# Key and value stage of a two-layer graph network: where the next block's values are split, and the order of its loads

**Profile.** How to read it: one execution, slowest core, us unless ns; L and a number is a source line. 1 busy time by engine, 2 the same in 40 slices (tenths; PEclk the granted TensorE clock), 3 DMA queues, 4 the chain that set the end, 5 groups by cost and what they waited for, 6 DMA issues and landing times. The chain is left out here.

```text
span 3220.6 us, 89412 instructions
## 1 busy us (share of the span) xinstructions
PE 3048.8 (95%) x29188; PEld 2389.7 (74%) x29188; DVE 2449.7 (76%) x4448; ACT 2074.5 (64%) x3270; POOL 267.5 (8%) x350
## 2 busy tenths in 40 slices
PE   7988599999999999999995979999999999999989
PEld 4445466666666666666643779999999999999944
DVE  3665788888888888888833788888888888888865
ACT  1454544544454444444414589999899999999765
POOL 0221000000000000000005320000000000000020
PEclk8999799999999999999997989999999999999989
DMA  4444313333333333333304231112115111111234
GB/s 147 153 155 108 69 62 79 78 81 81 79 85 85 85 85 85 85 85 85 72 16 127 69 106 48 51 54 60 57 47 189 49 51 47 51 54 54 77 140 154
DMA packets 205712, 268.98 MB, mean 84 GB/s; under 512 B 12192, under 2 KB 152736, under 8 KB 203232
## 3 DMA queue, kind: packets, MB, share of 16 engines
q1 hardware_dynamic: 195808, 224.37, 21.4%
q0 software_dynamic: 9728, 41.95, 7.4%
HBM read 271.20 MB, written 62.19 MB: 104 GB/s over the span
## 5 line engine op out<-in xcount | busy, mean ns | idle before, releaser
L1449 PE MATMUL psum<-x_parts,upper 128*128 128x195 bf16 x8192 | 1166.1, 248 | 16.0 <-DVE upper L1340 16.0
L1449 PE MATMUL psum<-x_parts,lower 128*128 128x130 f16 x8192 | 1166.0, 221 | 0.0
L1299 ACT ACTIVATE gate<-s_row,gate_d 128x512 int8<-128x512 f32 x1792 | 1099.6, 709 | 52.5 <-DMA s_row<-srow_dram 52.5
L1449 PEld LDWEIGHTS psum<-x_parts,upper 128*128 128x128 fp8e4 x8192 | 797.7, 97 | 16.5 <-issue 16.3
L1449 PEld LDWEIGHTS psum<-x_parts,lower 128*128 128x128 fp8e4 x8192 | 802.7, 98 | 0.0
L489 PE MATMUL psum<-h_t,g 128*128 128x256 f16 x6144 | 679.5, 274 | 50.3 <-DVE strip L551 35.6
L489 PEld LDWEIGHTS psum<-h_t,g 128*128 x6144 | 603.4, 98 | 127.0 <-issue 51.3
L505 PE MATMUL psum<-v,prob 128*128 (+1 forms) x1024 | 389.4, 380 | 0.0
L504 PE MATMUL psum<-v,prob 128*128 (+1 forms) x1024 | 389.3, 380 | 0.0
L506 PE MATMUL psum<-v,prob 128*128 (+1 forms) x1024 | 389.2, 380 | 0.0
L682 ACT ACTIVATE weight<-strip 128x512 f32 x256 | 161.3, 630 | 345.8 <-DVE strip L551 345.0
(11 more groups left out here) (191 smaller groups left out, 2937.8 us busy)
## 6 DMA issues: line engine op xcount, KB each, us to landing
adj<-adjT SPq DMA_DIRECT2D x256, 256.0 KB, 2.6
edges<-edge_dram SPq DMA_DIRECT2D x64, 512.0 KB, 4.0
edge_dram<-adjT POOLq DMA_DIRECT2D x32, 512.0 KB, 11.5
s_row<-srow_dram SPq DMA_DIRECT2D x64, 256.0 KB, 3.4
key_t<-keyT SPq DMA_DIRECT2D x8, 1024.0 KB, 5.4
x_tile<-x SPq DMA_DIRECT2D x32, 256.0 KB, 3.1
value_t<-valueT SPq DMA_DIRECT2D x8, 1024.0 KB, 5.3
ht_dram<-h_stage SPq DMA_DIRECT2D x16, 512.0 KB, 2.9
```

The source lines that it names most:

```text
L1299: ins = nc.scalar.activation(gate[:, c % RING, a], s_row[:, h % 2], ACT.Sign, scale=1.0, bias=node["gate_d"][:, t:t + 1, gr * GROUP + h])
L1449: return nc.tensor.matmul(psum[:, h % 2 * SUBS + s, cols], stationary, x[:, h, tile].rearrange("p q c -> p (q c)"), start=start, stop=stop ...
```

**Timings so far.**

| what | before |
|---|---|
| time, median of 3 (lowest, highest) | 3224.45 us (3223.73, 3227.68) |
| profiled execution: its own time, its span | 3222.58 us, 3220.6 us |
| mean granted TensorE clock, share of full speed | 0.972 |
| busy share of the span: PE, DVE, ACT, POOL | 95%, 76%, 64%, 8% |
| in the stage (60 to 285 us): PE waits for the low part of the values | 14.1 us in 6 waits, longest 3.1 |
| in the stage: ACT scaling of a row tile waits for VectorE | 91.8 us in 32 waits |
| in the stage: SP waits for the low part of the values | 32.7 us in 7 waits |
| key load, value load (1024 KB each), issue to landing, median | 5.4 us, 5.3 us |

**Task.**

```python
h = jnp.maximum(_layernorm(x, axis=-1), 0.0)            # x: 4096 x 512
# first layer, attention over the graph:
q = h @ Wq.T + bq;  k = key @ Wk.T + bk;  v = value @ Wv.T + bv
scores = jnp.einsum('nd,md->nm', q, k) / scale
adj_scores = jnp.where(jnp.abs(scores * adj) < 1e-05, -1e9, scores * adj)
x = x + (softmax(adj_scores) @ v) @ Wm.T + bm
# second layer: eight graph-attention heads and a four-layer MLP on the normalised x
```

**Change tried.** Three things change in the stage. ScalarE and VectorE split the next block's values at the end of the current block, after the last row tile's split, instead of the block's own values after its first eviction. The values of block 0 are split ahead of the loop. SyncE issues the value load ahead of the row tiles, before the loop and in it.

```diff
@@ SyncE
             load_key(0)
+            load_value(0)
             for n in range(2):
                 sp.dma_start(x_tile[:, n], xv[n]).then_inc(x_in[n], 16)
             sp.dma_start(ident[:], d["ident"]).then_inc(ident_in, 16)
-            load_value(0)
             with sp.Fori(0, B - 1) as m:
                 sp.wait_ge(key_low, m + 1)
                 load_key(m + 1)
-                next_x(m, 0)
                 sp.wait_ge(value_low, m + 1)
                 load_value(m + 1)
+                next_x(m, 0)
                 next_x(m, 1)
@@ ScalarE
+            def high_of_values(m):
+                act.wait_ge(value_in, m * 16 + 16)
+                nc.scalar.copy(value_half[:, 0], value_t[:]).then_inc(value_high, 1)
...
-                        if q == 0:
-                            act.wait_ge(value_in, m * 16 + 16)
-                            nc.scalar.copy(value_half[:, 0], value_t[:]).then_inc(value_high, 1)
                     act.wait_ge(turned, m * 4 + n + 1)
...
+                if not ended:
+                    wait_alone(act, tile_done, m * 8 + 2 * T, sems.act)
+                    high_of_values(m + 1)
...
             high_of_keys(0)
+            high_of_values(0)
             row_relu_norm(nc, act, x_tile[:, 0], scale, 0, norm_done, h_done)
@@ VectorE
+            def low_of_values(m):
+                dve.wait_ge(value_high, m + 1)
+                nc.vector.tensor_tensor(value_half[:, 1], value_t[:], value_half[:, 0], ALU.subtract).then_inc(value_low, 1)
...
-                            dve.wait_ge(value_high, m + 1)
-                            nc.vector.tensor_tensor(value_half[:, 1], value_t[:], value_half[:, 0], ALU.subtract).then_inc(value_low, 1)
                     dve.wait_ge(high_done, m * 4 + n + 1)
...
+                if not ended:
+                    low_of_values(m + 1)
...
             low_of_keys(0)
+            low_of_values(0)
             norm(0, 0, 1)
```

**After the run.** The edit hardly moved the run time (+0.23%).

| what | before | after |
|---|---|---|
| time, median of 22 runs (lowest, highest) | 3221.82 us (3216.65, 3227.68) | 3229.61 us (3225.33, 3234.71) |
| ratio to before, 95% interval | | 1.0023 (1.0017 to 1.0029) |
| profiled execution: its own time, its span | 3222.58, 3220.6 us | 3230.06, 3228.0 us |
| mean granted TensorE clock | 0.972 | 0.971 |

The account below looks back on a forecast made before the run. The prediction took a serial ScalarE and VectorE loop to bound the stage. 6 x 1.7 us of row-tile wait plus 7 x 0.3 us for the split, less about 1 us, gave 11 us; it forecast 3235 us, range 3222 to 3242.

Parts of the forecast that it names:

- a serial loop of ScalarE and VectorE: In the stage of some 220 us: row statistics, scaling, evictions and splits set the block period of about 27 us, not TensorE.
- The 4.2 us of the split: Values' copy 1.89 us and subtraction 2.29 us, moved ahead of the next block's first statistics, still in series: 0.3 us worse.
- a wait for the first evictions: In a steady block, the time of TensorE's vanished 3.11 us wait on values was to come back as this wait.
- A second megabyte ahead of the row tile: In the loop's loads: landing about 3.2 us later, need only 0.3 us later, some 1.7 us new wait in six steady blocks.
- About 1 us is gained in the first block: In the stage's first block: a gain of about 1 us, taken off the summed loss of 12.3 us.
- The sum, 11 us: Over the stage's blocks: 6 x 1.7 + 7 x 0.3 = 12.3 us, less about 1 us, so 11 us slower.
- The way to the other side: Loads overlap, split hides in ScalarE's idle block end: up to 2 us saved per block, about 3212 us; faster by over 0.2% 0.08.

**Why the prediction was right.**

The main cause of the slowdown is the order of loads: the row tile, issued behind a key load and a value load of 1 MB each, lands about 1.2 us a block after VectorE wants it. With the row tile's load put back ahead of the value load in the loop, the eight blocks took 185.9 us from the first subtraction of the keys to the last, against 193.7 us after and 183.9 before. That much the profiles show, one of each kernel; the time went from 1.0023 to 1.0011 of before, in intervals that just overlap. The forecast named this cause. What it had wrong is how the second load delays the tile, and two terms of its sum.

- *TensorE is not the limit in this stage, a serial loop of ScalarE and VectorE is.* Right. With some 28 us of TensorE's key products left out, the kernel took 3219.53 us against 3220.61, an interval of 0.9989 to 1.0007, and TensorE's wait for the values rose from 14.1 to 28.0 us. With the value load put ahead of the row tile in the kernel before, VectorE waited 32.9 us for the tile and the eight blocks took 34.1 us longer. That the chain runs on through ScalarE, with GpSimd's power of 0.55 us in it, is read from the timelines. The Trainium skill, in "Perfetto Trace Analysis", section "Identifying the Most-Contended Engine", would optimise the engine with the highest occupancy first, but judges TensorE by its arithmetic rate and the busy share of its weight loads, not by that of its matmuls. In this stage before (58 to 285 us), matmuls were busy 197.2 us, weight loads 100.9 and VectorE 135.7: by matmuls TensorE would lead, by weight loads it stands behind VectorE. The runs agree with the second reading.

- *The 4.2 us of the split only change their place in that loop, at a loss of about 0.3 us a block.* Right in mechanism and size. VectorE idles 1.11 us for the copy in the new place, 0.74 in the old. The start of VectorE's key subtraction repeats every 26.97 us in a steady block before (166.73 to 193.70) and every 27.29 us with the new split and the old order of loads (199.09 to 226.38), 0.32 us more. The forecast had TensorE's 14.1 us wait for the values come back as a wait for the first evictions; it came back mostly as one for the scaled row tile (12.4 us) and less as one for the evictions (7.5 us).

- *A second megabyte ahead of the row tile costs 3.2 us of landing, so the tile is 1.7 us late in six steady blocks.* Right that the tile is late and that the loop pays for it, too large, and only in part for the reason given. The waits came to 8.1 us in 7, of them 0.8 us in the first block, so about 1.2 us in each of the six others. In the steady block shown for each kernel the tile landed 6.2 us behind the issue of the key load before (0.68 us to its own issue, 5.5 to landing) and 9.15 us after (2.97 and 6.2). That is 3.0 us later, close to the forecast, but 2.3 of them are a later issue: SyncE first waits until VectorE has subtracted the values that the value load overwrites (13.0 us in 7 waits in the stage), and then issues that load, 0.7 us. The time from issue to landing, where the forecast looked for the whole 3.2 us, grew by 0.7. That the two together come so near is luck. How much of the 2.3 us would be left if the value load could be issued at once was not run. VectorE's need moved too, by 0.5 us where 0.3 was forecast, and before the change the tile had landed 1.3 us ahead of it, not 1.1. The Trainium skill, in "DMA: Bandwidth & Descriptors", section "Queues, rings and completion order", says that each DMA engine takes the descriptors of a ring in order. The landings agree: the value load, issued at 214.67 us, landed 6.2 us later, and the tile, issued at 215.35, 6.2 us after that issue, so behind it.

- *About 1 us is gained in the first block.* Nothing was. From the first subtraction of the keys to the second it is 21.89 us before and 21.92 after. Some 0.7 us were saved there, but the first row tile loaded in the loop came 0.78 us late, and with the old order of loads in the loop it came 0.82 us late as well. It was issued only after TensorE's first transposition, which the sum did not have.

- *The sum, 11 us.* The loop grew by 9.8 us, the stage by 10.0 us. The waits for the tile in six blocks were some 3 us smaller than forecast, and the first block's gain of 1 us did not come; these two errors partly cancel. The time grew by 7.8 us. The attention stage behind it, which the change does not touch, took 1632.1 us in the profile before (from its first VectorE instruction to the first reduction of the second layer) and 1629.4 after; it varied from 1628.3 to 1630.6 in four other kernels. Time and loop differ by up to 2.4 us in the other kernels too, both ways, so the missing 2 us stay open.

- *The way to the other side, about 3212 us: the tile in time, and the split hidden in ScalarE's idle time.* It did not happen in this change. The split could be hidden by another route: with the row tile first and VectorE's subtraction behind the next block's first statistics, the kernel took 3211.70 us, 0.9971 of before. That this is the forecast's figure is in part chance, since the tile was still late there by about 1.2 us a block.

**What to carry to other kernels.**

Where two engines hand work back and forth, find the loop first: an engine that is busy most of the time (TensorE here 197 of 227 us) may still be off the path, and a piece of work that moves along the loop saves nothing unless it moves into a gap of its engine (here the split lost 2.0 us in one place and gained 7.5 in another). Before loads are reordered in a queue, set for each one the time it is wanted against the bytes ahead of it, and against what the issuing engine must wait for before it may issue those: of the 3.0 us that the row tile came later here, 2.3 were its later issue, most of that such a wait. A small load that is wanted first belongs ahead of a large one that has a whole block of time. A wait that vanishes from one engine should be looked for on the others before it is counted as a gain.

**What the hardware showed unexpectedly.**

TensorE's granted clock fell in some blocks after short pauses and not in others. The windows view of the kernel after (us of the window, busy time of PE, PEld, DVE, ACT, POOL, then the granted clock, DMA share and GB/s):

```profile
217.00:219.00 2.00, 0.65 (x4) 0.42 (x4) 0.78 (x2) 2.00 (x4) 0.00 (x0) 0.81 1.05 408
219.00:223.00 4.00, 3.97 (x10) 1.49 (x11) 2.39 (x6) 0.08 (x1) 0.18 (x1) 0.50 0.51 191
```

After pauses of 2.01 and 0.87 us with four transpositions between them the clock stood at 0.50, the 1.2 GHz level, and 24 products took 8.32 us instead of 5.35; two blocks earlier, after pauses of 2.31 and 0.87 us, the same 24 took 5.35 us. Before, one and the same pause of 3.11 us was followed by 5.35 us for the 24 products in two blocks (185.12 and 212.07 us) and by 8.32 us in the next, with the clock at 0.50. The 24 products at 8.32 us, before and after:

```profile
239.02 8.32 PE L283 MATMUL psum<-wvm,value_half 128*128 128x512 f16 x24 [3.11 <-DVE value_half L367]
```

```profile
219.03 8.32 PE L283 MATMUL psum<-wvm,value_half 128*128 128x512 f16 x24 [0.87 <-DVE g L362]
```

What decides between the two levels is not shown. It did not lengthen the loop: before, the slow products lie between two key subtractions that start 26.97 us apart (220.62 to 247.59), and without slow ones it was 26.92 us (193.70 to 220.62). TensorE had slack in this stage.
